# Weighting sixteen gathered rows on ScalarE and adding them with a strided tensor_reduce on VectorE

## What was changed

ScalarE multiplies the 256 words of up_embed of each gathered row by the row's weight and writes them back in place: eight rows (k = 0 to 3 of both heads) between `take(0)` and `take_X(0, 0)`, eight (k = 4 to 7) after the last `take_XT(1, g)` and ahead of `silu(1)`. VectorE adds eight rows with one tensor_reduce over a view in which row and head are the innermost axes, once for each half, then adds the two halves, and adds that to the total. The first tensor_reduce stands behind the three taps of u = 0 and ahead of `level(1, 0)`, the second behind `level(2, 1)`. The multiply-adds between `level(0, 1)` and the taps are gone.

```diff
--- before.py
+++ after.py
@@ -34,6 +34,7 @@
 ALU = mybir.AluOpType
 ACT = mybir.ActivationFunctionType
 AX_X = mybir.AxisListType.X
+AX_XY = mybir.AxisListType.XY
 
 P = 128
 D = 256
@@ -139,7 +140,7 @@
                  "w_kq w_vz wo_in xb_in blocks_out blocks_in inv_out inv_in "
                  "diff_t exp_done kk_t ss_t v_t e_t x_t xt_t proj_t y0_t s_t o0_t ks_t y1_t o1_t "
                  "yt_t out_t silu_s sq_s rv_s x_s xt_s tap_s z_s S_s qs_s sumsq_s yT_s "
-                 "km_v kq_v ssk_v s_v at_v e_v conv_v ys0_v r1_v ys1_v xg_v acc_v rms_v elim_v dot_v "
+                 "row_s km_v kq_v ssk_v s_v at_v e_v conv_v ys0_v r1_v ys1_v xg_v acc_v rms_v elim_v dot_v "
                  "gn_p gm_p cols_p pick_p norm_p mt_p rms_p y_p zero_p scal_step silu_e sim_v mix_v").split()
         sm = {n: sem(n) for n in names}
         nums = [s.num for s in sm.values()]
@@ -164,7 +165,7 @@
 
         per = dict(proj_t=6, diff_t=2, kk_t=2, ss_t=2, e_t=6, x_t=4, xt_t=6, v_t=3, y0_t=1, yt_t=2, s_t=1, o0_t=1, ks_t=2,
                    y1_t=1, o1_t=1, out_t=2, silu_e=1, exp_done=2, tap_s=8, x_s=4, xt_s=6, silu_s=4, sq_s=2, sumsq_s=8,
-                   rv_s=8, S_s=1, qs_s=4, z_s=2, yT_s=2, dot_v=1, xg_v=4, e_v=6, conv_v=4, km_v=1, kq_v=1, ssk_v=2,
+                   rv_s=8, row_s=16, S_s=1, qs_s=4, z_s=2, yT_s=2, dot_v=1, xg_v=4, e_v=6, conv_v=4, km_v=1, kq_v=1, ssk_v=2,
                    s_v=1, at_v=2, rms_v=1, mix_v=1, elim_v=1, ys0_v=2, ys1_v=2, r1_v=4, acc_v=2, cols_p=1, zero_p=1,
                    gn_p=1, gm_p=8, rms_p=1, y_p=8, pick_p=1, norm_p=1, mt_p=2, w_vz=32, xb_in=16, wo_in=16, w_kq=32,
                    blocks_out=32, blocks_in=16, inv_out=32, inv_in=64)
@@ -730,6 +731,13 @@
                         act.wait_ge(sm["silu_s"], at("silu_s", u + 1))
                         A(sq[:, u, :], qkv[:, u, :], ACT.Square).then_inc(sm["sq_s"], 1)
 
+                def weigh(h):
+
+                    for s in range(2):
+                        for k in range(4 * h, 4 * h + 4):
+                            m = K * s + k
+                            A(rows[:, m, P:ROW], rows[:, m, P:ROW], ACT.Copy, scale=zc[:, 1, m:m + 1]).then_inc(sm["row_s"], 1)
+
                 def silu_z(n):
                     act.wait_ge(sm["proj_t"], at("proj_t", 5 + n))
                     A(z[:, 2 * n:2 * n + 2, :], ps[:, 7 - n, :].rearrange("p (t c) -> p t c", t=2), ACT.Silu).then_inc(sm["z_s"], 1)
@@ -760,6 +768,8 @@
                 if front:
                     take(0)
                 if back:
+                    act.wait_ge(sm["silu_e"], at("silu_e", 1))
+                    weigh(0)
                     take_X(0, 0)
                     take_XT(0, 0)
                     take_X(0, 1)
@@ -775,6 +785,7 @@
                     for g in range(2):
                         take_X(1, g)
                         take_XT(1, g)
+                    weigh(1)
                 if front:
                     silu(1)
                 if place["u"]:
@@ -1118,22 +1129,11 @@
                     st.did(V.tensor_tensor_reduce(out=rows[:, k, 0:P], in0=rows[:, k, 0:P], in1=h2c[:, :], scale=1.0, scalar=0.0,
                                                   op0=ALU.mult, op1=ALU.add, accum_out=dot[:, k:k + 1]))
 
-                def expert_mix(k0, k1):
-
-                    for k in range(k0, k1):
-                        for s in range(2):
-                            m = 8 * s + k
-                            if k == 0 and s == 0:
-                                if place["u"]:
-                                    dve.wait_ge(sm["acc_v"], last("acc_v"))
-                                sums[s] = st.did(V.scalar_tensor_tensor(out=mix[:, s, :], in0=rows[:, m, P:ROW], scalar=zc[:, 1, m:m + 1],
-                                                                        in1=total, op0=ALU.mult, op1=ALU.add))
-                            elif k == 0:
-                                sums[s] = st.did(V.tensor_scalar(mix[:, s, :], rows[:, m, P:ROW], zc[:, 1, m:m + 1], None, ALU.mult))
-                            else:
-                                st.wait(sums[s])
-                                sums[s] = st.did(V.scalar_tensor_tensor(out=mix[:, s, :], in0=rows[:, m, P:ROW], scalar=zc[:, 1, m:m + 1],
-                                                                        in1=mix[:, s, :], op0=ALU.mult, op1=ALU.add))
+                def expert_sum(h):
+
+                    dve.wait_ge(sm["row_s"], at("row_s", 8 * h + 8))
+                    v = rows[:, :, P:ROW].rearrange("p (s k) d -> p d s k", s=2)[:, :, :, 4 * h:4 * h + 4]
+                    sums[h] = st.did(V.tensor_reduce(mix[:, h, :], v, AX_XY, ALU.add))
 
                 def eliminate(j0, j1):
 
@@ -1199,13 +1199,11 @@
                     second_outputs(st, nx)
                     level(0, 0)
                     level(0, 1)
-                    dve.wait_ge(sm["silu_e"], at("silu_e", 1))
-                    expert_mix(0, 3)
                 if front:
                     for d in (1, 2, 3):
                         tap(0, d)
                 if back:
-                    expert_mix(3, 4)
+                    expert_sum(0)
                     level(1, 0)
                     level(1, 1)
                 if front:
@@ -1218,14 +1216,16 @@
                 if back:
                     level(2, 0)
                     level(2, 1)
-                    expert_mix(4, 6)
+                    expert_sum(1)
+                    st.wait(sums[1])
+                    if place["u"]:
+                        dve.wait_ge(sm["acc_v"], last("acc_v"))
+                    sums[0] = st.did(V.tensor_tensor(mix[:, 0, :], mix[:, 0, :], mix[:, 1, :], ALU.add))
                 if front:
                     causal_part()
                 if back:
-                    expert_mix(6, 8)
-
-                    st.wait()
-                    V.tensor_tensor(total, mix[:, 0, :], mix[:, 1, :], ALU.add).then_inc(sm["mix_v"], 1)
+                    st.wait(sums[0])
+                    V.tensor_tensor(total, total, mix[:, 0, :], ALU.add).then_inc(sm["mix_v"], 1)
                 if front:
                     dve.wait_ge(sm["blocks_in"], at("blocks_in", 16))
                     dve.wait_ge(sm["zero_p"], at("zero_p", 1))
```

## The program it belongs to

```python
x = L0_attn_hidden_states                       # (8, 256, 256) float32
xn = _layernorm(x, axis=-1)
x = x + attention(xn) + experts(xn)
...
def experts(hidden_states):                     # h: down-projected token, 128 wide
    ...
    indices = ...                               # 8 heads x 8 experts for each token
    de = down_embed[indices]                    # rows of 128
    ue = up_embed[indices]                      # rows of 256
    z = jnp.einsum('btd,bthkd->bthk', h, de)
    z = silu(z * softmax(sc, axis=-1))
    return jnp.einsum('bthk,bthkd->btd', z, ue)
```

## Where the time went without the edit

| what | value |
|---|---|
| median of three runs | 3465.53 us |
| profiled execution, its own time | 3462.73 us |
| its span in the profile | 3460.9 us |
| TensorE busy | 2991.3 us (86%) |
| VectorE busy | 3049.7 us (88%) |
| ScalarE busy | 1802.9 us (52%) |
| GpSimd busy | 2222.2 us (64%) |
| mean granted TensorE clock | 0.957 of full speed |
| chain of waits, by engine | VectorE 36%, GpSimd 28%, TensorE 24%, issue 8%, DMA 2%, ScalarE 1% |

### Its profile

The page is one execution under the profiler, slowest core; times in us unless marked ns, Lnnn a source line. Parts: engine busy times, 40 slices in busy tenths (PEclk is TensorE's granted clock), DMA queues, the critical chain, the costliest instruction groups (busy, mean ns, idle before and its releaser), DMA issues.

```text
span 3460.9 us, 57801 instructions
## 1 busy us (share of the span) xinstructions
PE 2991.3 (86%) x18444; PEld 2427.2 (70%) x18444; DVE 3049.7 (88%) x10219; ACT 1802.9 (52%) x4114; POOL 2222.2 (64%) x2653
## 2 busy tenths in 40 slices
PE   5770799989998999899989998999899989999997
PEld 3340577777777777777777777777777777777776
DVE  7888699989998999899989998998899989999996
ACT  2230455555554555555555554555555555555553
POOL 0000777777776777677767776777677677777764
PEclk8885899999999999999999999999999999999999
DMA  1000545454554545445445454454455545455543
GB/s 59 1 1 3 144 136 147 133 140 131 139 144 123 143 134 139 131 135 151 131 125 146 133 147 119 137 148 131 131 135 138 147 126 141 134 139 144 139 135 88
DMA packets 541840, 428.05 MB, mean 124 GB/s; under 512 B 247009, under 2 KB 450785, under 8 KB 541537
## 3 DMA queue, kind: packets, MB, share of 16 engines
q1 hardware_dynamic: 476000, 222.98, 23.8%
q0 software_dynamic: 65536, 201.39, 21.3%
HBM read 345.61 MB, written 45.09 MB: 113 GB/s over the span
## 4 chain that ended last, share of the span: by engine, by line
DVE 36%; POOL 28%; PE 24%; issue 8%; DMA 2%; ACT 1%; SPq 1%; POOLq 0%; DVEq 0%; ACTq 0%
POOL rows L876 16%; DVE qkv L1102 9%; POOL xg L855 8%; DVE rows L1118 6%; PE ps L463 5%; PE ps L542 5%; DVE mix L1135 4%; PE ps L480 4%; POOL rms L852 3%; DVE E L1090 3%; PE ps L627 2%; PE ps L484 2%; DVE acc L1067 2%; PE ps L454 1%; DVE topi L946 1%
## 5 line engine op out<-in xcount | busy, mean ns | idle before, releaser
L876 POOL DMA_INDIRECT rows<-table,pick x1024 | 1057.7, 1033 | 322.7 <-issue 322.7
L728 ACT ACTIVATE qkv<-qkv 128x512 f32<-128x512 f32 x256 | 161.4, 630 | 620.1 <-DVE qkv L1102 620.1
L514 PEld LDWEIGHTS ps<-X,AT 128*128 128x128 f32 x3072 | 373.3, 198 | 103.6 <-DMA XT<-whole 100.6
L514 PE MATMUL ps<-X,AT 128*128 128x128 f32 x3072 | 395.5, 284 | 53.0 <-DMA XT<-whole 52.9
L534 PE MATMUL ps<-XT,E 128*128 128x128 f32 x3072 | 401.3, 277 | 0.0
L1102 DVE SCALAR_TENSOR_TENSOR qkv<-raw,cwv,qkv 128x510 f32<-128x510 f32 (+2 forms) x384 | 394.1, 1027 | 6.8
L1135 DVE SCALAR_TENSOR_TENSOR mix<-rows,zc,mix 128x256 f32<-128x256 f32 x896 | 375.5, 477 | 0.0
L534 PEld LDWEIGHTS ps<-XT,E 128*128 128x128 f32 x3072 | 369.6, 192 | 0.0
L723 ACT ACTIVATE raw<-ps 128x512 f32<-128x512 f32 x256 | 153.1, 598 | 406.5 <-PE ps L480 406.5
L863 POOL TENSOR_SCALAR gm<-cst,gn 128x128 f32<-128x128 f32 x512 | 346.7, 693 | 6.7
L527 PEld LDWEIGHTS ps<-E,XT 128*128 128x128 f32 x2048 | 256.0, 193 | 108.2 <-DVE E L1090 73.8
(11 more groups left out here) (166 smaller groups left out, 6485.4 us busy)
## 6 DMA issues: line engine op xcount, KB each, us to landing
Wvz<-wvz SPq DMA_DIRECT2D x64, 512.0 KB, 3.5
xb<-xnT SPq DMA_DIRECT2D x64, 512.0 KB, 4.3
whole<-AT SPq DMA_DIRECT2D x128, 256.0 KB
X<-whole SPq DMA_DIRECT2D x128, 256.0 KB, 3.2
XT<-whole SPq DMA_DIRECT2D x128, 256.0 KB, 3.8
wo<-woh SPq DMA_DIRECT2D x65, 256.0 KB, 4.3
Wkq<-wkq SPq DMA_DIRECT2D x64, 256.0 KB
rows<-table,pick POOLq DMA_INDIRECT x1024
```

What stands on the lines that cost most here:

```text
L514: done = mm(ps[:, g, (a % 4) * P:(a % 4 + 1) * P], AT_b[:, a, :], src[:, a, :], start=True, stop=True)
L876: pool.indirect_dma_start(rows[:, m, :], None, table[:, :], bass.IndirectOffsetOnAxis(ap=pick[:, m:m + 1], axis=0)).then_inc(gathered, 16)
```

## On the chip

Run time went up by 5.2%.

The changed kernel takes 3640.04 us (median of 8 runs, 3628.63 to 3647.61). The kernel before, run beside it, takes 3459.0 us (8 runs). The ratio is 1.0519, 95% interval 1.0501 to 1.0536: 5.2% slower, 181 us, 2.8 us in each of the 64 passes. The prediction had the direction right and was 114 us short; 3640 us lies above its range.

A forecast was written before the change was run, and what follows sets the result against it. The prediction took the pass to be set by the loop through VectorE's third block of E and GpSimd's gather; 0.94 us later over 64 passes gave 3465.5 + 60, about 3526 us, range 3480 to 3595 us.

The forecast's parts named there:

- the price of the reduce: In each half: eight multiply-adds, 3.2 us, become one tensor_reduce of about 2.3 us; that alone would give 0.9 us a pass.
- a slower strided reduce: Upward risk: a strided reduce slower than the contiguous one would push the time up; no size or chance of its own.
- VectorE's total would fall: Whole kernel: VectorE's busy total falls, but as idle time gained, not span; no size given.
- The wait for ScalarE and the first half: Ahead of the third block of E: the reduce waits for eight copies, about 3.1 us; the block begins 0.94 us later.
- what moves the third block of E: GpSimd idles 5.57 us until VectorE has done this block, so whatever moves it moves the pass.
- The prediction's term for this stretch: Up to the third block of E: 0.94 us later a pass, 60 us over 64 passes.
- The second half: Behind the third block of E: silu(1), kq and projection 2 slip about 3 us; TensorE's 3.70 us xg wait takes most.
- ScalarE's room: Behind the third block of E: silu(1) held back about 3 us, mostly taken by TensorE's 3.70 us wait for xg.
- The slip of the X copies: Behind the first eight ScalarE copies: X copies slip by 3.1 us, but the matmuls they feed should be done by then.

## Looking back

### Why the prediction was right in its direction and 114 us short

**What made the kernel slower.** In each half of a pass VectorE now waits about 1.0 us for eight ScalarE copies and then runs a tensor_reduce of 3.75 us, where eight multiply-adds of about 0.40 us had waited for nothing. Either of the two costs time alone, and both together cost more than their sum. Without the copies and the wait for them (the sum then has no weights) the kernel took 3536.7 us, 76 us more than before; with the copies, and each reduce replaced by three quick tensor_tensor adds, it took 3533.8 us, 73 us more; with copies and reduces 3640.0 us, 181 us more. Taking away either one gives back 103 to 106 us, so these shares cannot be added up. One reading, argued and not shown apart, is that each alone still has some of GpSimd's room to hide in: GpSimd's share of the chain of waits was 28% before, 25% with the quick sums, 19% without the copies, and 3% with both.

**The step that failed: the price of the reduce.** The prediction took 2.3 us for a tensor_reduce of 2048 words, doubling a reduce of 1024 contiguous words that took 1220 ns, "if the strided view costs nothing". The view does cost something: the reduce took 3.75 us, 128 times. Appended behind the kernel's work, with the other engines idle, the strided form took 3592 ns and a contiguous one of the same size 2286 ns. With the two reduces replaced by three tensor_tensor adds each (2.4 us together) and all else kept, the time fell by 106 us, from 3640.0 to 3533.8 us. With a sum that costs about what was forecast, the kernel is 73 us slower than before where 60 us had been forecast, and ends within 8 us of the forecast 3526 us. The prediction named a slower strided reduce as a risk upward and put no figure on it. Its statement that VectorE's total would fall failed with the same price: the total rose from 3049.7 to 3144.1 us, and with the tensor_tensor adds it fell to 2968.6 us.

The Trainium skill, in "Vector Engine (DVE) Microarchitecture Reference", section "Measured stream behaviour on trn2", says that a port keeps its full rate only when consecutive elements come in runs of at least two adjacent 4-byte words, and gives 1.73 ns per column for one source of two that hops 4 KiB at every element. The trace agrees for long steps: 3592 ns over 2048 words is 1.75 ns a word. It differs for a short one: with a step of 8 bytes no two words are adjacent, and the reduce still took 2286 ns, 1.12 ns a word; there the measurement decides. The Trainium skill, in "SBUF — State Buffer", section "Door 1: The DMA port swizzle", speaks of 16-byte lines that want at least two hits each; all the steps tried (4, 8, 1024 and 1536 bytes) agree with that.

**The wait for ScalarE and the first half: right in kind.** The prediction said that the first reduce would wait for eight copies of about 3.1 us, placed behind the copies of projection 0. The copies took 3.19 us in the chain of waits, and VectorE was idle ahead of every one of the 128 reduces, 129.9 us in all. It also said that what moves the third block of E, for which GpSimd's gathering waits, moves the pass. With the first half of the change alone (k = 0 to 3) the stretch from the first to the third block of E grew by 1.90 us, the pass by 1.75 us, and the kernel took 3573.6 us, 112 us more. The prediction's term for this stretch was 0.94 us a pass. With the tensor_tensor sums it grew from 6.51 to 7.03 us, 0.52 us; with the strided reduces it grew by 1.62 us.

**The second half: wrong.** The prediction said that behind the third block of E, TensorE's wait of 3.70 us for xg (the gated output, which GpSimd scales and TensorE then transposes) would take up most of what the second half holds back. That was the wait of one pass, and the longest one between 1500 and 2540 us of the kernel before. The 25 waits of that stretch come to 46.0 us, 1.8 us each:

```profile
PE ps L454 <- POOL xg L855: 46.0, 25, 3.7
```

With the whole change the distance from the third block of E to kq grew by 4.75 us, 3.51 us of that was given back before xg, and 1.24 us a pass stayed. With only the second half of the change (k = 4 to 7) the kernel took 3507.3 us, 45 us more than before, and the waits for xg had fallen from 133.6 to 25.4 us in all. Some of this is the place of the sum: the kernel before had only four of these eight multiply-adds ahead of kq, and the change puts all eight rows there. No run has the second sum behind kq, so its share is open.

**ScalarE's room: over-rated.** The slip of silu(1) was held to be absorbed with the rest of the second half. With the kernel before and sixteen ScalarE copies a pass into a spare tile, for which VectorE never waits, the time was 3513.0 us, 52 us more. ScalarE had been busy for half of the span, but the copies stood ahead of silu(1), for which TensorE's products and then VectorE's kq wait: VectorE's wait for kq rose from 2.9 to 101.0 us. The slip of the X copies, by contrast, was harmless as forecast: with the tensor_tensor sums VectorE waited only 6.4 us in all for the matmuls that feed the blocks of E (10.3 us before), and 27.4 us with the copies alone.

**That quick sums land at 3534 us, beside the forecast 3526 us, is partly a meeting of errors.** With the tensor_tensor sums, the first stretch lost less than forecast (0.52 instead of 0.94 us) and the part from the third block of E to the next xg lost 0.45 us where nothing had been forecast. The total fitted; the split did not.

### What to carry to other kernels

Before many small instructions are put into one tensor_reduce, look at its innermost step: here 2048 float32 words took 2.29 us at a step of 4 or 8 bytes and 3.59 us at 1024 or 1536 bytes, and a tree of three tensor_tensor adds over the same rows took 2.4 us. An engine that is half idle is not free for more work at every place: here sixteen copies ahead of silu(1) cost 52 us. Look for what stands behind the new work in the engine's own order, and who waits for that. Room for a slip is better read from the total of a wait over all passes than from one pass, and two parts of a change that share the same room have to be summed before it is compared.

### What the runs showed of the hardware that had not been expected

The step of a reduce, as above: 3592 ns against 2286 ns.

TensorE's granted clock fell behind a short idle time. In the changed kernel TensorE waits for km ahead of projection 1. Its timeline (start us, duration us, idle before in brackets):

```profile
1766.96 2.83 PE L481 MATMUL ps<-xnT,Wkq 128*128 128x512 f32 x4 [1.30 <-DVE km L1153]
```

and the stretches around it (length, busy us of TensorE, of its weight load, VectorE, ScalarE and GpSimd, granted clock, DMA share, GB/s):

```profile
1766.00:1768.00 2.00, 1.04 (x3) 0.56 (x4) 1.90 (x8) 0.00 (x0) 1.53 (x3) 0.99 0.00 0
1768.00:1770.00 2.00, 2.00 (x5) 0.96 (x4) 1.97 (x8) 0.17 (x1) 1.69 (x2) 0.50 0.57 147
1770.00:1772.00 2.00, 2.00 (x14) 2.00 (x13) 1.97 (x6) 1.47 (x3) 1.39 (x3) 0.66 0.81 224
1772.00:1776.00 4.00, 4.00 (x38) 4.00 (x37) 2.29 (x4) 3.11 (x8) 3.12 (x3) 1.00 0.82 231
```

After 1.30 us without a matmul the clock was still granted in full (0.99) in the first stretch, then at 0.50 of full speed (1.2 GHz) from 1768 to 1770 us and for part of the next two microseconds (mean 0.66), and from 1772 us at 2.4 GHz again. This did not happen in every pass: one pass earlier the same four matmuls took 1.98 us behind 1.31 us of idle time. Over the whole trace, the projections from Wkq were busy for 278.3 us instead of 250.3 us. They stayed at 250.3 us with the tensor_tensor sums, where VectorE reaches km sooner and TensorE does not wait for it. They rose to 277.6 us with the reduces alone, to 284.3 us with the first half alone, and to 265.2 us in the changed kernel with the extra reduces appended, each time with over 80 us of waiting for km:

```profile
L481 PE MATMUL ps<-xnT,Wkq 128*128 128x512 f32 x512 | 278.3, 671 | 82.0 <-DVE km L1153 82.0
```

```profile
L481 PE MATMUL ps<-xnT,Wkq 128*128 128x512 f32 x512 | 265.2, 643 | 81.9 <-DVE km L1153 81.9
```

So 15 to 34 us of TensorE time come with the slow first sum, differently in two executions of the same passes; that the idle time is what brings the clock down is argued from these four traces and not shown by a run of its own. In the pass shown, the chain of waits passes through this projection.
